# First weights from ScalarE's queue, first projections ordered by high parts, identity turned while TensorE waits

### Which function is being tuned?

```python
qkv = (x @ w_qkv).reshape(b, t, 3, H, D)          # H = 16, D = 64
q, k, v = (qkv[:, :, 0], qkv[:, :, 1], qkv[:, :, 2])
gate = jax.nn.sigmoid((x @ w_gate).reshape(b, t, H, D))
q = jax.nn.elu(q) + 1.0
k = jax.nn.elu(k) + 1.0
k_cum = jnp.cumsum(k, axis=1)
kv = jnp.cumsum(k[..., None, :] * v[..., :, None], axis=1)
numerator = jnp.einsum('bthj,bthij->bthi', q, kv)
denominator = jnp.einsum('bthj,bthj->bth', q, k_cum)
out = numerator / (denominator[..., None] + 1e-06)
out = (out * gate).reshape(b, t, H * D) @ w_out
...
x = _layernorm(x + out)
# two of 8 experts for each row, chosen from the sum of its first two values; 128 -> 512 -> 128
x = _layernorm(x + experts(x))
```

### What was edited?

The weights of the first two groups of queries and keys are issued by ScalarE instead of SyncE, whose queue goes on with values and gates. The first lot's projections take the high-weight matmuls of queries and keys first and wait for the low weights only ahead of the last two of six; they wait for the high weights of their own group. VectorE makes the low parts of the values' and gates' first weights ahead of `rows` 0 and 1. TensorE transposes the identity six times before the first rows and six times after them, into a tile that is not read.

```diff
@@ SyncE
             load_x(0)
-            for j in range(2):
-                load_qk(2 * j)
-                load_qk(2 * j + 1)
-                load_vg(j)
+            load_vg(0)
+            load_qk(2)
+            load_qk(3)
+            load_vg(1)
@@ ScalarE
+            def load_first(g):
+                for part in range(2):
+                    act.dma_start(w_full[:, g, 256 * part:256 * part + 256],
+                                  w_qkv[:, HDALL * part + 256 * g:HDALL * part + 256 * g + 256]).then_inc(w_in[g], 16)
+
+            load_first(0)
+            load_first(1)
@@ VectorE
             low_weights(0)
             low_weights(1)
+            low_weights(4)
             rows(0, 0, 0)
+            low_weights(6)
             rows(0, 0, 1)
-            low_weights(4)
             rows(0, 0, 2)
-            low_weights(6)
             rows(0, 0, 3)
@@ TensorE
+            def project_first(f):
+
+                pe.wait_ge(w_hi_ready, f // 2 + 1)
+                if f >= 2:
+                    pe.wait_ge(exp_done, f - 1)
+                for low in range(2):
+                    if low:
+                        pe.wait_ge(w_ready, f // 2 + 1)
+                    for part in range(2):
+                        turned = HD if part and f >= 2 else 0
+                        x_hi, x_lo = (t[0][:, :, turned:turned + P] for t in (xt_hi, xt_lo))
+                        cols = slice(256 * part + P * (f % 2), 256 * part + P * (f % 2) + P)
+                        hi, lo = w_hi[:, f // 2, cols], w_lo[:, f // 2, cols]
+                        dst = ps_p[f % 2][:, 256 * part:256 * part + 256].rearrange("p (b t) -> p b t", b=B)
+                        for i, (lhs, rhs) in enumerate([(lo, x_hi)] if low else [(hi, x_hi), (hi, x_lo)]):
+                            last = nc.tensor.matmul(dst, lhs, rhs, start=not low and not part and i == 0, stop=low == 1,
+                                                    skip_group_check=True)
+                last.then_inc(pe_qk, 1)
+
+            def warm(count):
+                for i in range(count):
+                    nc.tensor.transpose(ps_t[:, 0:P], ident[:], ident[:])
+
             pe.wait_ge(consts, 1)
+            warm(6)
             turn_x(0)
+            warm(6)
+            pe.wait_ge(xt_ready, 1)
             for f in range(LOT):
-                pe.wait_ge(w_ready, f // 2 + 1)
-                project_qk(0, 0, 0, f)
+                project_first(f)
```

### Where does the old version spend its time?

The page is one execution under the profiler, slowest core; times in us unless marked ns, Lnnn a source line. Parts: engine busy times, 40 slices in busy tenths (PEclk is TensorE's granted clock), DMA queues, the critical chain, the costliest instruction groups (busy, mean ns, idle before and its releaser), DMA issues.

```text
span 351.3 us, 15022 instructions
## 1 busy us (share of the span) xinstructions
PE 311.6 (89%) x5853; PEld 287.5 (82%) x5854; DVE 245.7 (70%) x841; ACT 196.1 (56%) x453; POOL 128.4 (37%) x199
## 2 busy tenths in 40 slices
PE   4899999999999999999999999963189999999950
PEld 3788899999999999999999999952039999889950
DVE  3865487878878788788788877776834566667550
ACT  4767556655655666556556565500057787666510
POOL 2706122331431323323313223334366554444543
PEclk9999999999999999999999999999589999999995
DMA  7999200100100100100000000000011100000000
GB/s 210 328 312 405 82 10 4 33 19 5 34 4 17 35 2 19 31 6 19 18 20 17 5 17 19 3 20 15 11 34 33 39 18 23 15 15 18 25 15 15
DMA packets 11692, 17.26 MB, mean 49 GB/s; under 512 B 1488, under 2 KB 7792, under 8 KB 11120
## 3 DMA queue, kind: packets, MB, share of 16 engines
q1 hardware_dynamic: 10096, 13.22, 11.9%
q0 software_dynamic: 1536, 3.17, 3.0%
HBM read 10.05 MB, written 6.33 MB: 47 GB/s over the span
## 4 chain that ended last, share of the span: by engine, by line
PE 78%; DVE 6%; issue 5%; POOL 5%; DMA 2%; ACT 1%; POOLq 1%; ACTq 0%; DVEq 0%
PE ps_p L1132 28%; PE ps_p L1394 8%; PE ps_o L1404 8%; PE ps_m L1279 7%; PE ps_o L1198 6%; PE ps_o L1211 4%; PE ps_s L1175 4%; PE ps_t L1273 4%; PE ps_t L1187 4%; PE ps_m L1227 2%; PE ps_t L1227 2%; POOL rows_all L570 1%; DMA out_dram<-y,idx_to 1%; PE ps_s L1126 1%; POOL out_dram L554 1%
## 5 line engine op out<-in xcount | busy, mean ns | idle before, releaser
L480 POOL TENSOR_TENSOR og<-num,rden 128x512 f32<-128x512 f32 x32 | 33.7, 1052 | 134.3 <-DVE num L781 134.3
L590 ACT ACTIVATE expo<-ps_p 128x512 f32<-128x512 f32 x64 | 38.5, 602 | 51.2 <-PE ps_p L1132 51.2
L754 DVE SCALAR_TENSOR_TENSOR qk<-expo,relu 128x512 f32<-128x512 f32 x64 | 44.4, 712 | 14.5 <-ACT relu L591 14.1
L1394 PE MATMUL ps_p<-xt_all,w_now 128*128 x312 | 41.8, 277 | 1.7 <-ACT expo L700 0.9
L1132 PE MATMUL ps_p<-xt_hi,w_hi 128*128 128x256 f32 x128 | 40.1, 313 | 2.2 <-DVE w_lo L912 1.9
L1394 PEld LDWEIGHTS ps_p<-xt_all,w_now 128*128 128x128 f32 x312 | 37.8, 192 | 3.2 <-issue 2.9
L591 ACT ACTIVATE relu<-ps_p 128x512 f32<-128x512 f32 x64 | 38.7, 605 | 0.0
L1132 PE MATMUL ps_p<-xt_hi,w_lo 128*128 128x256 f32 x128 | 36.7, 286 | 0.0
L1132 PE MATMUL ps_p<-xt_lo,w_hi 128*128 128x256 f32 x128 | 36.6, 286 | 0.0
L1132 PE MATMUL ps_p<-w_hi,xt_hi 128*128 128x256 f32 (+1 forms) x96 | 33.5, 349 | 0.7 <-ACT relu L591 0.5
L1279 PE MATMUL ps_m<-wo,ogt 128*128 128x128 f32 x256 | 32.7, 280 | 1.5 <-DVE z L807 0.8
(11 more groups left out here) (181 smaller groups left out, 871.9 us busy)
## 6 DMA issues: line engine op xcount, KB each, us to landing
lots<-rows_all SPq DMA_DIRECT2D x4, 1032.0 KB, 11.3
w_tab<-in_L_ffn_W_dram SPq DMA_DIRECT2D x1, 2048.0 KB, 10.2
x_in<-in_L_attn_x_dram SPq DMA_DIRECT2D x8, 128.0 KB, 2.8
w_full<-in_L_attn_w_qkv_dram SPq DMA_DIRECT2D x8, 128.0 KB, 3.2
x_res<-in_L_attn_x_dram SPq DMA_DIRECT2D x16, 64.0 KB, 1.9
w_full<-in_L_attn_w_qkv_dram SPq DMA_DIRECT2D x2, 256.0 KB, 4.4
w_full<-in_L_attn_w_gate_dram SPq DMA_DIRECT2D x2, 256.0 KB, 4.6
wo<-in_L_attn_w_out_dram SPq DMA_DIRECT2D x1, 512.0 KB, 5.7
```

The lines of the kernel that those rows point to most:

```text
L480: nc.gpsimd.tensor_tensor(og[:], num[:], rden[:].broadcast_to([P, 2 * LOT, HD]), ALU.mult).then_inc(og_ready, 1)
L590: nc.scalar.activation(expo[f % 2][:], ps_p[f % 2][:], ACT.Exp)
L754: nc.vector.scalar_tensor_tensor(qk[:, LOT * g + f, :, :, :].rearrange("p a b t -> p (a b t)"), expo[f % 2][:], 1.0, relu[f % 2][:], ALU.m ...
L1394: last = nc.tensor.matmul(ps_p[i][:, f * P:f * P + P], w1_now[job.slot4][:, f * P:f * P + P], rows, start=True, stop=True)
```

### How long did it take before?

| | |
|---|---|
| median of 3 runs | 352.5 us (352.15 to 354.12) |
| the profiled execution's own time | 353.06 us |
| its span | 351.3 us |
| TensorE busy | 311.6 us (89%) |
| VectorE busy | 245.7 us (70%) |
| ScalarE busy | 196.1 us (56%) |
| GpSimd busy | 128.4 us (37%) |
| DMA engines busy, 0 to 3 us / 3 to 5.67 us / 5.67 to 8.56 us | 0.31 / 0.87 / 0.96 |
| bytes moved in the same stretches | 85 / 211 / 327 GB/s |

### Did it help?

Run time went up by 1.2%.

The changed kernel takes 356.25 us (median of 6 runs, 355.39 to 357.77) against 352.32 us for the kernel before (6 runs beside it, 350.86 to 354.12). The ratio is 1.0116, 95% interval 1.0075 to 1.0157: about 4.1 us slower, above the whole forecast range.

What follows compares the result with a forecast made beforehand. The prediction took the opening, the first 17 us before TensorE is busy nearly all the time, as all that changes. Its terms, 1.3 + 0.3 - 0.4 = 1.2 us saved, gave 351.3 us, range 350.2 to 352.8.

Steps and rivals of the forecast that it cites:

- the opening's effect moves the rest of the run unchanged: From 17.14 us on TensorE is busy nearly all the time, so the opening's saving, 1.2 us, moves the rest forward unchanged.
- nothing need be counted for ScalarE's earlier issue: Opening loads: first weights come about 0.5 us earlier, but DMA engines are near full from 3 us, so nothing was counted.
- the turns give the fast rate at the first projections, 1.3 us: TensorE's first twelve matmuls: turning the identity from about 1.7 us cuts them from 2.94 to 1.62, saving 1.3 us.
- ScalarE's stretch starts 1.3 us earlier: ScalarE's opening chain, 8.64 to 12.7 us: whole stretch 1.3 us earlier, not 2.0, as it still converts the second weights.
- the gate projections no longer stop for their low parts, 0.29 us: Gate projections in the opening: no stop for the low parts any more, adding 0.29 us to the saving.
- the output weights, which must have landed before the first key transposes, allow 0.4 us less: Output weights landed at 14.2, key transposes at 14.56; they come earlier only as bytes ahead do: 0.4 us taken off.
- The way to a slower end that was named: Opening: table load ahead of ScalarE's issues, first weights behind 512 KB, 2 us late, fast rate returns 1.0: 353.5 us.

### Why was the prediction wrong?

The main cause, in two parts. First, the stream: the twelve turns of the identity lengthen TensorE's program, and two stops of 1.0 us appear at 74 and 118 us. With twelve tiny turns added to the kernel before, and nothing else changed, it took 355.45 us against 352.85 (ratio 1.0081, 1.0054 to 1.0108; 2.9 us). Second, the loads: the first weights, issued by ScalarE while SyncE issues the values' and gates', are converted 1.25 and 2.6 us later. With the loads alone changed, the kernel took 354.74 us against 353.47 (ratio 1.0047, 1.0012 to 1.0082; 1.7 us); with the whole change but the turns, 354.72 us (1.0046; 1.6 us). The 2.9 and 1.7 us add up to 4.6, and the change measured 4.1 (2.6 to 5.5); as each of the two is known to about 1 us, the sum is a rough one. With the whole change but the loads the kernel took 354.89 us against 353.47 (1.0047, 1.0009 to 1.0086).

The traces show what TensorE waits for in the stops: its instructions. Between 18 and 236 us the eight traces have 23 stretches of over 0.25 us without a matmul or a weight load, beside one wait for GpSimd of some 2.35 us in each, and all 23 end 1.28 to 1.52 us after a packet of 16,384 bytes of instructions has landed; such packets come some 5 us apart. The stops stand at the same few places of the stream, whatever the kernel: behind 436 or 437, 686 or 687, 939 or 940, 2,702 and 4,710 matmuls and weight loads, counted from the first. Twelve more matmuls with their weight loads move the program 24 places against these. In the kernel before, place 2,702 lies behind a projection of twelve matmuls: the packet landed at 71.81, and the projection kept TensorE busy until 73.14, 1.33 us later. With the tiny turns it lies behind the first matmul of that projection: the packet landed at 70.72, TensorE was done at 71.04 and stood until 72.04.

Point by point:

- That the opening's effect moves the rest of the run unchanged. This step failed, and it failed worst. With the values' and gates' loads held until the first rows were there, the opening ended 0.45 us earlier than before the change, and the kernel took 355.36 us against 353.47. The prediction put nothing down for a longer stream. Between 60 and 130 us the trace of the kernel before has no wait of TensorE at all, though it has two stops of the same kind earlier (0.65 and 0.66 us, until 23.37 and 36.49).
- That nothing need be counted for ScalarE's earlier issue, because the DMA engines are near full and shared. The sharing was seen, its sign was not followed: with engines at 0.98 from 3 to 5.67 us, a load that shares them with 512 KB which nobody needs yet comes later, not at the same time. The first two conversions moved from 4.26 and 5.76 to 5.51 and 8.38; with the other loads held back they stood at 4.05 and 5.38. The Trainium skill, "DMA: Bandwidth & Descriptors", section "Queues, rings and completion order", says that each DMA engine takes turns between the queues that have work for it, packet by packet; the traces agree in the effect, with 4.6 us from issue to landing for the first weights beside the other loads and 2.8 us with those held back; the turns themselves they do not show.
- That the turns give the fast rate at the first projections, 1.3 us. They did not here. In the changed kernel all twelve turns run at the slow rate, and so do the first projections, with matmuls of 0.41 us until 7.7; with the turns alone added to the kernel before, until 10.4, and the second lot starts at 17.13 instead of 17.07. The rate rose during the last turns in two traces only, that of the change with the loads put back and that with the other loads held (the second six turns took 1.36 and 1.43 us, against 1.49), and there the first projections were fast. As the turns alone and the change with the loads put back have their turns at the same times, what decides this is not shown. In the changed kernel the saving would have bought little even so: ScalarE, not TensorE, waited for the second group of weights until 8.38.
- That ScalarE's stretch starts 1.3 us earlier. Its first exponential began at 8.92 instead of 7.36, because in its order the second conversion stands in front of it and that waited for its load. With the loads put back it began at 6.28, 1.1 us earlier than before the change, so this step fell with the loads.
- That the gate projections no longer stop for their low parts, 0.29 us. The new order had a price that the sum left out: in the changed kernel ScalarE waits 0.62 us for the second `rows`, which stand behind the gates' low parts. With the loads put back VectorE waits 1.01 us for GpSimd in this order; that the second lot starts as late as 17.80 there comes more from TensorE's granted clock, which fell to 0.50 from 11.44 to 14.85. With the other loads held it started at 16.62 in the same order. And there was nothing to save: in the changed kernel the low parts were ready at 12.4, and yet the gates' first weight load, at 15.36, stands behind the same 0.29 us of idleness:

```profile
15.36 0.19 PEld L1140 LDWEIGHTS ps_p<-w_hi,xt_hi 128*128 128x128 f32 x1 [0.29 <-issue]
```

- That the output weights, which must have landed before the first key transposes, allow 0.4 us less. This term was never reached: they landed at 13.4 (issued at 6.81, 6.6 us), and the first key transposes came at 16.6.
- The way to a slower end that was named: table load ahead of the issues, first weights queued behind 512 KB, the opening 2 us late, 353.5 us. Its condition was wrong (the table load ran at 2.76, behind the four issues), and yet its effect came, 2.07 us, through sharing. The Trainium skill, "ScalarE: Activation LUTs", section "What ACT_TABLE_LOAD costs", gives about 1,283 ns for the load; the trace agrees with 1.28 us.

In the profiled execution there is a third piece, for which no run isolates a cause. After the last 2.35 us wait of TensorE (at 235.67; before, at 232.09) its granted clock is lower than it was before. The stretches 236 to 238 and 238 to 240 us of the kernel after (length, busy us and instructions of TensorE, its weight load, VectorE, ScalarE, GpSimd; granted clock, DMA share, GB/s):

```profile
236.00:238.00 2.00, 1.91 (x63) 1.61 (x65) 0.86 (x5) 0.60 (x1) 0.00 (x0) 0.66 0.03 8
238.00:240.00 2.00, 2.00 (x25) 1.88 (x18) 1.48 (x5) 0.00 (x0) 0.51 (x1) 0.50 0.00 0
```

and the stretches behind the same wait in the kernel before:

```profile
232.00:234.00 2.00, 1.82 (x68) 1.52 (x68) 1.21 (x9) 0.60 (x1) 0.03 (x1) 1.00 0.03 8
234.00:236.00 2.00, 2.00 (x30) 1.92 (x21) 1.71 (x5) 0.00 (x0) 0.74 (x1) 1.00 0.00 0
```

0.50 is the level of 1.2 GHz, 1.00 that of 2.4. This adds 0.65 us (lag 3.58 to 4.23). It came in four of the five kernels with the longer stream, not with the full turns alone, and in none of the three without.

What stays open: runs show that the stream's length decides, and the traces, one for each kernel, tie the stops to the loading of instructions; no run varied that loading, and another number of turns was not tried.

### What carries over to other kernels?

Moving a load to a second queue did not make it earlier here, where the DMA engines were full; what else was issued over all queues at that time decided, and a wait that holds the unneeded bytes back brought the conversions of the first weights 1.5 and 3.0 us forward against the changed kernel. Before crediting a gain in the opening, hold it against a trace of the whole run, landmark by landmark: a lag that grows in a stretch where nothing was changed is a cause of its own. And instructions that cost nothing where they stand can cost 2 us far behind: padding a program with as many tiny instructions shows it in one run, and a stop without a wait in front can be held against the instruction packets among the trace's DMA records.

### What did the hardware show beyond this?

- Two stops of 0.7 to 1.0 us in a stream without waits, at places fixed by TensorE's stream (five kernels of five), and none there without the twelve extra turns (three of three). Between the two stops TensorE shows 1,004 matmuls and as many weight loads, 2,008 records, eight times 251, and one instruction packet comes for each 251. The Trainium skill, "Runtime: NRT & Kernel Launch", section "Instruction fetch mechanics", says that an engine's instructions are refilled in blocks of 16 KiB, 256 instructions, at a cost that is mostly hidden. The traces agree on the size, with packets of 16,384 bytes; on the cost they differ where little work lies between a packet and the place that needs it: 1.0 us was not hidden.
- A printed clock of 1.00 does not mean the fast rate where the trace has no record of the clock. In the kernel before the first record begins at 8.93 us; the windows ahead of it print 1.00, while matmuls of 256 columns take 0.41 us there and 0.28 us from 8.94 on. The first record begins at 7.95 us in the changed kernel, 9.93 with the loads alone, 10.49 with the full turns alone and 14.94 without turns, and each time the matmuls turn fast within 0.1 us of it. In a stretch recorded at 0.50, the level of 1.2 GHz (11.44 to 14.85 us with the loads put back), the same matmuls take 0.41 to 0.42 us.
- The same twelve turns at the same times brought the fast rate at 4.6 us in one trace (the loads put back) and left it slow until 10.4 us in another (the turns alone). One trace of each does not show what made the difference.
